# Transposes as two 64-row halves in two row tiles, beside 64-row scores, in a two-attention, two-expert-layer kernel on eight cores

## The chip, the cores and the metric

The kernel runs on all eight NeuronCores of one Trainium2 chip. Every core computes two of the sixteen sequences from input to output, with no exchange between cores. The time is device microseconds of the slowest core; the value given is the median of the runs.

## The reference

`x` is (16, 512, 128) in float32. Four sublayers follow each other, each with a residual and a layer norm ahead of it:

```python
x = x + attn_a(layernorm(x))   # 16 heads of 64, causal; attn_a returns its input + out @ Wo
x = x + ffn(layernorm(x))      # 8 experts of 128x128, top 2 of a softmax gate
x = x + attn_b(layernorm(x))   # 16 heads of 8, biases, scores * exp(-alpha * |i - j|) before softmax
x = x + ffn(layernorm(x))
```

Both attentions compute, per head, the scores (512x512), a softmax over the keys, and the product with the values. In the first, only keys up to the query count.

## The kernel before

A core's two sequences are its two lanes. `run` walks through time slots; lane 1 is OFFSET = 4 slots behind lane 0, and in each slot every engine does lane 0's part and then lane 1's, in this order in its own queue. A lane's slots are: 68 of the first attention (A), a tail with the projection and the expert layer, a head of the second attention (B) of `HEAD_SLOTS[B]` = 12, 68 slots of B, and a tail. Only where both lanes are in A does PE interleave them (`both_a`).

The unit of work of both attentions is one tile of 128 queries of one head, 64 units per lane. Softmax runs along the free dimension, and the product with the values needs keys on the partitions, so each unit is transposed on PE.

*A, step n of a lane.* PE computes the scores of unit n: 64 rows (a head's features, in the upper or lower half of the rows by the head's parity), 128 queries and 128, 256, 384 or 512 keys, in three float32r matmuls of high and low parts (L1098). As the lanes are one head apart, the two lanes' scores lie in different row halves. DVE adds the mask and takes the minimum (L825), ACT takes exponentials with their sum (L555), DVE inverts the sum (L816), POOL scales the rows (L419). LAG = 3 steps later PE transposes the unit, one to four matmuls against `ident` (L1113), and ACT copies the turned tile to `probs_t` (L547) one step after that. At n % 8 == 6 comes a block of values by probabilities of a pair of heads (L1078), kept by ACT (L534); at n % 4 == 0 the projection of the next query or key part (L970 to L972), kept by ACT (L526).

*B, step n of a lane.* PE computes scores of 128 queries and 512 keys in one float32r matmul over 128 rows (L1181): the 32 features-by-parts rows of four heads are stacked in `q_stack`, and `k_pad` holds the keys of one head with zeros in the rows of the other three. DVE multiplies with the decay and takes the maximum (L879), POOL subtracts (L428), PE transposes three steps later (L1192, four matmuls), ACT takes the exponential out of PSUM (L582). Every eight units PE multiplies values by probabilities (L1156), every sixteen it turns the sums of a quad of heads (L1164) and DVE normalises them (L858, L861).

*Where B's operands come from.* In B's head PE makes query and key (L1044, slot 6), ACT adds the biases (slot 7), DVE splits into high and low parts (L842, L844, slot 8) and signals `halves_ready`. SP, in one queue for both lanes, issues the transfers of `stack` (L357), four per lane and quad, sorted by `STACK_AT`. POOL's `pad_keys` (L409) then multiplies the stacked keys with a 0/1 column per head.

*Banks.* Each lane has three PSUM banks `R` that scores and turned tiles take in turn, and one bank `O`. A step's scores wait for an earlier step's copy out of the same bank:

```python
def scores_bank(l, n):
    return R[l][2 * n % len(R[l])]
def turned_bank(l, stage, m):
    return R[l][(2 * (m + LAG[stage]) + 1) % len(R[l])]
```

## Time and profile before

| | |
|---|---|
| median of 3 runs | 425.18 us (425.15 to 426.43) |
| the profiled execution | 425.79 us; span of its slowest core, 2: 423.8 us |
| spans of the eight cores | 420.7 to 423.8 us, granted clock 0.974 to 0.983 |
| PE busy | 383.0 us (90%), 2868 matmuls; weight loads 283.0 us (67%) |
| DVE, ACT, POOL busy | 248.0 (59%), 267.1 (63%), 196.2 us (46%) |
| chain that ended last, by engine | PE 72%, DVE 7%, ACT 7%, issue 6%, POOL 5% |

PE is TensorE's matmul, PEld its weight load, DVE VectorE, ACT ScalarE, POOL GpSimd, SP the engine that issues most transfers (SPq its queue). Busy times are unions of the recorded durations; a matmul's record ends with its latency, so records overlap, and the distance between starts tells more than the duration.

### The profile page before, as it was taken

To read this page: it belongs to the slowest core of one execution; us is meant where nothing else is said; L and a number is where in the kernel's file an instruction comes from. 1 tells how busy PE (TensorE), PEld (TensorE's weight loads), DVE (VectorE), ACT (ScalarE), POOL (GpSimd) and SP (SyncE) were. 2 spreads that over 40 slices of the span, in tenths; PEclk is the share of its full clock that TensorE was granted. 3 is DMA by queue.
4 is the path that set the end of the run, shared out by engine and by line. 5 is a ranking of instruction groups with operands and counts; after the bars stand their busy time and mean duration, and the time that the engine had idled before them with its cause. 6 is when DMAs were issued, how large, how long until landed. Compare 5 with 4: busy or idle time off the path is not lost.

```text
span 423.8 us, 9034 instructions; the slowest of 8 cores (420.7 to 423.8 us)
## 1 busy us (share of the span) xinstructions
PE 383.0 (90%) x2868; PEld 283.0 (67%) x2868; DVE 248.0 (59%) x985; ACT 267.1 (63%) x692; POOL 196.2 (46%) x315
## 2 busy tenths in 40 slices
PE   1599998999999999999899757999999999996996
PEld 1466665566656655666788735887787877864885
DVE  1866744543554445430358776877686776834684
ACT  1368987988888888884036432676575675662364
POOL 1623433433343434441000339999799798640000
PEclk9999999999999999999999996999999999998699
DMA  7710000000000000000000028203000000000001
GB/s 168 208 39 2 0 2 2 1 2 0 2 2 1 3 2 0 2 1 2 2 0 2 1 57 183 61 23 79 2 3 2 1 3 1 2 2 2 1 2 50
DMA packets 10990, 9.68 MB, mean 23 GB/s; under 512 B 2336, under 2 KB 8384, under 8 KB 10944
## 3 DMA queue, kind: packets, MB, share of 16 engines
q1 hardware_dynamic: 9600, 8.25, 8.0%
q10 hardware_dynamic: 1344, 0.85, 0.8%
q8 instruction: 24, 0.39, 0.4%
q14 instruction: 22, 0.18, 0.1%
HBM read 4.38 MB, written 0.52 MB: 12 GB/s over the span
## 4 chain that ended last, share of the span: by engine, by line
PE 72%; DVE 7%; ACT 7%; issue 6%; POOL 5%; DMA 2%; SPq 0%; DVEq 0%; POOLq 0%; ACTq 0%
PE R L1192 13%; PE O L1078 9%; PE R L1181 7%; PE R L1113 7%; PE O L1156 7%; PE R L1098 7%; ACT units L555 4%; PE O L970 3%; PE O L1143 3%; PE O L972 2%; PE O L971 2%; POOL units L419 2%; DMA tokens<-in 2%; PE O L1008 2%; PE R L970 2%
## 5 line engine op out<-in xcount | busy, mean ns | idle before, releaser
L419 POOL TENSOR_SCALAR units<-units,inverse_sum 128x128 f32<-128x128 f32 (+3 forms) x128 | 67.8, 535 | 107.7 <-DVE inverse_sum L816 107.7
L825 DVE CUSTOM_DVE_ANT_0 units<-R,causal 128x128 f32<-128x128 f32 (+3 forms) x128 | 61.3, 480 | 82.0 <-issue 71.2
L582 ACT ACTIVATE probs_t<-R 128x512 f32<-128x512 f32 x128 | 75.5, 600 | 51.9 <-PE R L1192 46.4
L879 DVE CUSTOM_DVE_ANT_0 units<-R,decay 128x512 f32<-128x512 f32 x128 | 85.6, 691 | 34.8 <-issue 29.7
L428 POOL TENSOR_SCALAR units<-units,max_b 128x512 f32<-128x512 f32 x128 | 87.7, 703 | 16.0 <-DVE max_b L879 15.7
L1192 PE MATMUL R<-ident,units 128*128 128x128 f32 x512 | 77.7, 275 | 1.8 <-DVE max_b L879 1.4
L555 ACT ACTIVATE units<-units,neg_max 128x128 f32<-128x128 f32 (+3 forms) x128 | 72.9, 570 | 5.0 <-DVE neg_max L825 5.0
L1192 PEld LDWEIGHTS R<-ident,units 128*128 128x128 f32 x512 | 63.2, 142 | 12.6 <-issue 4.4
L1181 PE MATMUL R<-k_pad,parts 128*128 128x512 f32 x128 | 62.2, 493 | 4.3 <-POOL k_pad L409 4.3
L547 ACT ACTIVATE probs_t<-R 128x128 f32<-128x128 f32 (+3 forms) x128 | 55.7, 440 | 4.3 <-PE R L1113 4.3
L1113 PE MATMUL R<-ident,units 128*128 128x128 f32 x320 | 53.8, 288 | 4.8 <-POOL units L419 2.7
L1098 PE MATMUL R<-k_pad,parts 64*128 64x384 f32 (+3 forms) x384 | 49.6, 350 | 1.7 <-ACT probs_t L547 1.6
L1113 PEld LDWEIGHTS R<-ident,units 128*128 128x128 f32 x320 | 33.8, 141 | 23.5 <-issue 10.9
L1098 PEld LDWEIGHTS R<-k_pad,parts 64*128 64x128 f32 x384 | 30.8, 187 | 16.7 <-issue 13.5
L384 POOL TENSOR_TENSOR rstd<-var_eps,minus_half 128x4 f32<-128x4 f32 x8 | 8.2, 1027 | 68.0 <-DVE var_eps L710 68.0
L1078 PE MATMUL O<-probs_t,tokens 128*64 128x512 f32 (+3 forms) x256 | 38.0, 439 | 0.0
L1181 PEld LDWEIGHTS R<-k_pad,parts 128*128 128x128 f32 x128 | 24.8, 197 | 10.7 <-issue 9.8
L1156 PE MATMUL O<-probs_t,heads_a 128*32 128x256 f32 x512 | 30.9, 382 | 0.0
L1078 PEld LDWEIGHTS O<-probs_t,tokens 128*64 128x64 f32 x256 | 17.0, 136 | 19.6 <-issue 16.7
L555 ACT ACTIVATION_READ_ACCUMULATOR units<-units,neg_max 128x1 f32 x128 | 26.3, 205 | 0.0
L409 POOL TENSOR_SCALAR k_pad<-parts,head_rows 128x512 fp32r<-128x512 f32 x32 | 22.3, 700 | 6.3 <-DMA parts<-heads_a 6.3
L534 ACT ACTIVATE heads_a<-O 128x512 f32<-128x512 f32 x16 | 9.6, 599 | 20.7 <-PE O L1078 20.7
(135 smaller groups left out, 557.9 us busy)
## 6 DMA issues: line engine op xcount, KB each, us to landing
parts<-heads_a SPq DMA_DIRECT2D x32, 128.0 KB, 2.4
heads_a<-in SPq DMA_DIRECT2D x2, 512.0 KB, 9.2
tokens<-in SPq DMA_DIRECT2D x2, 256.0 KB, 6.8
probs_t<-in ACTq DMA_DIRECT2D x2, 256.0 KB, 6.7
probs_t<-in SPq DMA_DIRECT2D x2, 256.0 KB, 9.4
wo_sb<-in SPq DMA_DIRECT2D x1, 512.0 KB, 10.6
out<-tokens SPq DMA_DIRECT2D x4, 128.0 KB, 1.9
decay<-in SPq DMA_DIRECT2D x1, 448.0 KB, 6.7
```

The source lines that it names most:

```text
L419: nc.gpsimd.tensor_scalar(probs_a[l][:, m % P_SLOTS[A], 0:cols], probs_a[l][:, m % P_SLOTS[A], 0:cols], inverse_sum[l][:, m:m + 1], 1.0, A ...
L428: nc.gpsimd.tensor_scalar(logits_b[l][:, m % P_SLOTS[B], :], logits_b[l][:, m % P_SLOTS[B], :], -1.0, max_b[l][:, m:m + 1], ALU.mult, ALU. ...
L555: nc.scalar.activation(probs_a[l][:, e % P_SLOTS[A], 0:cols], probs_a[l][:, e % P_SLOTS[A], 0:cols], ACT.Exp, scale=-1.0, bias=neg_max[l][ ...
L582: nc.scalar.activation(probs_tb[l][:, t // 2 % PT_SLOTS_B, :, P * (i % 2):P * (i % 2) + P], turned_bank(l, B, t)[:, :].rearrange("p (j q) ...
L825: nc.vector.tensor_tensor_reduce(out=probs_a[l][:, n % P_SLOTS[A], 0:cols], in0=scores_bank(l, n)[:, 0:cols], in1=causal[:, SEQ - cols:SEQ ...
L879: nc.vector.tensor_tensor_reduce(out=logits_b[l][:, e % P_SLOTS[B], :], in0=scores_bank(l, e)[:, :], in1=decay[:, first:first + SEQ], scal ...
L1078: mm = nc.tensor.matmul(O[l][DK * hh:DK * hh + DK, P * j:SEQ], v_a[l][:, j, DK * (h % V_HEADS):DK * (h % V_HEADS) + DK], probs_t[l][:, h % ...
L1098: mm = nc.tensor.matmul(scores_bank(l, n)[:, 0:cols], q[rows, slot, queries], k[rows, slot, 0:cols], start=(which == 0), stop=(which == 2))
L1113: mm = nc.tensor.transpose(turned_bank(l, A, m)[:, P * j:P * j + P], probs_a[l][:, m % P_SLOTS[A], P * j:P * j + P], ident[:, :])
L1156: mm = nc.tensor.matmul(O[l][ROW * hh:ROW * hh + ROW, HALF * half:HALF * half + HALF], v_b[l][:, j, QUAD * g + hh:QUAD * g + hh + 2, :].re ...
L1181: nc.tensor.matmul(scores_bank(l, n)[:, :], q_stack[l][:, g, P * i:P * i + P], k_pad[l][:, (QUAD * g + hh) % K_SLOTS, :], start=True, stop ...
L1192: mm = nc.tensor.transpose(turned_bank(l, B, m)[:, P * j:P * j + P], logits_b[l][:, m % P_SLOTS[B], P * j:P * j + P], ident[:, :])
```

## The change

Scores of B get 64 rows: `stack` puts two heads above each other in a tile, each with its 32 rows in its own half of 64, for queries and keys alike; the other 32 rows of each half hold zeros in the query tile, from one memset by POOL (`zero_rows`). `k_pad`, `pad_keys` and the constant `head_rows` leave; `parts` grows to ten slots. `stack` now issues 16 transfers of 8 partitions per lane and quad. B's head has 10 slots instead of 12.

Transposes are cut: rows 0 to 63 and rows 64 to 127 of a 128x128 tile are turned by two matmuls with 64 moving columns, in two row tiles, into two banks. In A the two halves alternate (`turn_in_turn`); in B the four halves of the row tile that the scores don't use come first, then the other four (`turn_halves`). Lane 1 takes each quad's heads in swapped order, so its scores lie in the other row half.

Banks: in A each lane has two banks for scores, and both lanes' turned halves share the other two. In B a lane has one bank for scores and two for the turned halves. The waits follow from this, and ACT's copies of A now wait for both lanes.

```diff
-PAD_FIRST_AT = 10
-PAD_AT = [11, 13, 15, 17]
-STACK_AT = [0, 5, 7, 23]
-HEAD_SLOTS = [8, PAD_FIRST_AT + 2]
+STACK_AT = [0, 5, 18, 34]
+HALF_P = P // 2
+HEAD_SLOTS = [8, 10]
...
+def head_at(l, place):
+    return place ^ l
...
-        parts = sbs("parts", [P, QUADS + 2, SEQ], f32r)
+        parts = sbs("parts", [P, 10, SEQ], f32r)
...
-        k_pad = sbs("k_pad", [P, K_SLOTS, SEQ], f32r)
+        k_hi, k_lo = [t[:, 6:8, :] for t in parts], [t[:, 8:10, :] for t in parts]
+        q_stack, k_stack = [t[:, 0:4, :] for t in parts], [t[:, 6:10, :] for t in parts]
...
-        R = [[pb(f"R{l}{n}") for n in range(3)] for l in LANES]
+        banks = [ctx.enter_context(nc.psum_tensor(f"R{l}", [P, 3, SEQ], f32)) for l in LANES]
+        R = [[t[:, n, :] for n in range(3)] for t in banks]
+        scores_a_banks = [[R[0][0], R[1][1]], [R[1][0], R[1][2]]]
...
+        def scores_bank(l, stage, n):
+            return R[l][0] if stage == B else scores_a_banks[l][n % 2]
+        def turned_a(l, blocks):
+            return banks[0][:, 1:3, SEQ // 2 * l:SEQ // 2 * l + HALF_P * blocks]
+        def turned_b(l):
+            return banks[l][:, 1:3, 0:HALF_P * TILES]
+        def turned_before(l, stage, at):
+            return min(max(at - OFFSET * l - LAG[stage], 0), UNITS)
...
             def stack(l, g):
                 if g == 0:
+                    sp.wait_ge(rows_zeroed[l], 1)
                     sp.wait_ge(halves_ready[l], 2)
                 if g >= 2:
-                    sp.wait_ge(k_padded[l], QUAD * (g - 1))
-                k_place = QUADS + g % 2
-                for r in range(REPS):
...
+                    sp.wait_ge(sb_done[l], 2 * GROUP * (g - 1))
+                for hh in range(QUAD):
+                    feats = slice(ROW * g + HD * hh, ROW * g + HD * hh + HD)
+                    tile = 2 * (g % 2) + hh // 2
+                    for r in range(REPS):
+                        first, q_half, k_half = HALF_P * (hh % 2) + HD * r, r // 2, 2 + r % 2
+                        sp.dma_start(parts[l][first:first + HD, tile:tile + 7:6, :].bitcast(f32),
+                                     qk_parts[l][feats, q_half:k_half + 1:k_half - q_half, :]).then_inc(stacked[l][g], 16)
...
+            def zero_rows(l):
+                pool.wait_ge(sa_done[l], UNITS)
+                nc.gpsimd.memset(q_stack[l][:, :, :].bitcast(f32), 0.0).then_inc(rows_zeroed[l], 1)
...
             def tail_a(l, k):
+                if k == 0:
+                    zero_rows(l)
...
+            def copy_turned(l, n, other):
                 t = n - LAG[A] - 1
                 if 0 <= t < UNITS:
                     h, i = unit_a(t)
                     act.wait_ge(ta_done[l], t + 1)
+                    if 0 <= other - LAG[A] - 1 < UNITS:
+                        act.wait_ge(ta_done[1 - l], other - LAG[A])
...
+            def both_a(n):
+                for l in LANES:
+                    copy_turned(l, n[l], n[1 - l])
+                for l in LANES:
+                    rest_a(l, n[l])
...
-                    if n >= LAG[A] + 2:
-                        pe.wait_ge(pta_ready[l], n - LAG[A] - 1)
-                    elif n >= len(R[l]):
-                        pe.wait_ge(max_ready[l], n - len(R[l]) + 1)
+                    if n == 0:
+                        pe.wait_ge(fused_split, FUSED_GROUPS)
+                    if n >= 2:
+                        pe.wait_ge(max_ready[l], n - 1)
...
+            def turn_halves(to, of, blocks, first):
+                for a, half in enumerate((first, 1 - first)):
+                    rows = slice(HALF_P * half, HALF_P * half + HALF_P)
+                    for j in range(blocks):
+                        mm = nc.tensor.transpose(to[:, half, HALF_P * j:HALF_P * j + HALF_P], of[rows, P * j:P * j + P], ident[rows, rows])
+                return mm
+            def turn_in_turn(to, of, blocks):
+                for j in range(blocks):
+                    for half in range(2):
+                        rows = slice(HALF_P * half, HALF_P * half + HALF_P)
+                        mm = nc.tensor.transpose(to[:, half, HALF_P * j:HALF_P * j + HALF_P], of[rows, P * j:P * j + P], ident[rows, rows])
+                return mm
+            def turn_a(n, lanes):
+                at = max(n[l] + OFFSET * l for l in lanes)
+                for l in LANES:
+                    if turned_before(l, A, at):
+                        pe.wait_ge(pta_ready[l], turned_before(l, A, at))
+                for l in lanes:
+                    m = n[l] - LAG[A]
                     i = unit_a(m)[1]
                     pe.wait_ge(norm_ready[l], m + 1)
...
+                    turn_in_turn(turned_a(l, i + 1), probs_a[l][:, m % P_SLOTS[A], :], i + 1).then_inc(ta_done[l], 1)
...
             def step_b(l, n):
...
-                        pe.wait_ge(stacked[l][g], REPS * 16)
-                    if n % (2 * GROUP) < GROUP and n % 2 == 0:
-                        pe.wait_ge(k_padded[l], QUAD * g + hh + 1)
-                    if n >= LAG[B] + 2:
-                        pe.wait_ge(ptb_ready[l], n - LAG[B] - 1)
-                    elif n >= len(R[l]):
-                        pe.wait_ge(decayed[l], n - len(R[l]) + 1)
...
+                        pe.wait_ge(stacked[l][g], QUAD * REPS * 16)
+                    if n >= 1:
+                        pe.wait_ge(decayed[l], n)
+                    first = 1 - hh % 2
+                    rows, tile = slice(HALF_P * (hh % 2), HALF_P * (hh % 2) + HALF_P), 2 * (g % 2) + hh // 2
+                    nc.tensor.matmul(scores_bank(l, B, n), q_stack[l][rows, tile, P * i:P * i + P], k_stack[l][rows, tile, :],
                                      start=True, stop=True).then_inc(sb_done[l], 1)
                 m = n - LAG[B]
                 if 0 <= m < UNITS:
                     pe.wait_ge(shifted[l], m + 1)
...
+                    if m >= 1:
+                        pe.wait_ge(ptb_ready[l], m)
+                    turn_halves(turned_b(l), logits_b[l][:, m % P_SLOTS[B], :], TILES, first).then_inc(tb_done[l], 1)
```

## Rows read from the trace of the kernel before

**Rows 1.** Busy us (x instructions) by stretch: PE, PEld, DVE, ACT, POOL, clock, DMA, GB/s.

```profile
55.21:183.66 128.45, 122.67 (x856) 78.97 (x856) 61.72 (x311) 109.33 (x335) 50.85 (x96) 1.00 0.01 1
265.05:370.53 105.48, 105.45 (x1003) 83.80 (x1002) 79.27 (x257) 68.21 (x118) 93.43 (x139) 1.00 0.08 17
```

**Rows 2.** Timeline of PE in B: start us, duration us, what.

```profile
300.18 0.48 PE L1181 MATMUL R<-k_pad,parts 128*128 128x512 f32 x1
...
300.85 0.48 PE L1181 MATMUL R<-k_pad,parts 128*128 128x512 f32 x1
...
302.37 1.93 PE L1156 MATMUL O<-probs_t,heads_a 128*32 128x256 f32 x32
304.24 0.50 PE L1181 MATMUL R<-k_pad,parts 128*128 128x512 f32 x1
...
305.36 0.48 PE L1181 MATMUL R<-k_pad,parts 128*128 128x512 f32 x1
```

**Rows 3.** Timeline of DVE in the same stretch; in brackets the idle time before.

```profile
300.16 0.69 DVE L879 CUSTOM_DVE_ANT_0 units<-R,decay 128x512 f32<-128x512 f32 x1
...
300.83 0.69 DVE L879 CUSTOM_DVE_ANT_0 units<-R,decay 128x512 f32<-128x512 f32 x1
...
304.91 0.69 DVE L879 CUSTOM_DVE_ANT_0 units<-R,decay 128x512 f32<-128x512 f32 x1 [2.03 <-issue]
...
306.33 0.68 DVE L879 CUSTOM_DVE_ANT_0 units<-R,decay 128x512 f32<-128x512 f32 x1
```

**Rows 4.** Timeline of ACT in A behind a values block.

```profile
110.42 0.60 ACT L534 ACTIVATE heads_a<-O 128x512 f32<-128x512 f32 x1 [0.67 <-PE O L1078]
111.56 0.28 ACT L547 ACTIVATE probs_t<-R 128x128 f32<-128x128 f32 x1 [0.54 <-PE R L1113]
112.17 0.73 ACT L555 ACTIVATE units<-units,neg_max 128x512 f32<-128x512 f32 x1 [0.33 <-DVE neg_max L825]
```

**Rows 5.** Weight loads of one burst of transposes, in three growing windows.

```profile
73.67 0.14 PEld L1113 LDWEIGHTS R<-ident,units 128*128 128x128 f32 x1 [0.25 <-issue]
73.67 0.20 PEld L1113 LDWEIGHTS R<-ident,units 128*128 128x128 f32 x2 [0.25 <-issue]
73.67 0.31 PEld L1113 LDWEIGHTS R<-ident,units 128*128 128x128 f32 x3 [0.25 <-issue]
```

**Rows 6.** A's scores of 128 columns, both lanes, in two row tiles.

```profile
111.56 0.55 PE L1098 MATMUL R<-k_pad,parts 64*128 64x128 f32 x6
```

**Rows 7.** The same for one lane in one row tile, and its weight loads.

```profile
24.61 0.55 PE L1098 MATMUL R<-k_pad,parts 64*128 64x128 f32 x3
24.61 0.18 PEld L1098 LDWEIGHTS R<-k_pad,parts 64*128 64x128 f32 x1 [0.37 <-DVE k_pad L696]
24.61 0.29 PEld L1098 LDWEIGHTS R<-k_pad,parts 64*128 64x128 f32 x2 [0.37 <-DVE k_pad L696]
```

**Rows 8.** SP's issues of one stack, and the time from issue to landing.

```profile
249.92 2.67 SPq L357 DMA_DIRECT2D parts<-heads_a  x4
...
DMA to landing us min/median/max: 2.3/2.4/3.5
```

**Rows 9.** SP's issues with 8 rows, and one with 128 rows (ns min/median/max).

```profile
15.86 1.44 SPq L337 DMA_DIRECT2D be_sb<-in  x4
...
L339 SPq DMA_DIRECT2D bk_sb<-in x1: 432/432/432, 17.7 to 17.7; - x1
```

**Rows 10.** Lane 1's query matmuls on PE, and DVE's last split of it.

```profile
248.31 1.10 PE L1044 MATMUL R<-probs_t,bq_sb 128*128 128x512 f32 x2 [0.78 <-ACT probs_t L503]
...
251.92 0.69 DVE L844 TENSOR_TENSOR heads_a<-probs_t,heads_a 128x512 fp32r<-128x512 f32 x1
```

**Rows 11.** PE at the start of B: lane 1's first scores and the next.

```profile
261.04 1.20 PE L1181 MATMUL R<-k_pad,parts 128*128 128x512 f32 x2
```

**Rows 12.** POOL at the end of A, and its memset in B's head.

```profile
194.58 0.59 POOL L419 TENSOR_SCALAR units<-units,inverse_sum 128x384 f32<-128x384 f32 x1 [3.82 <-DVE inverse_sum L816]
...
245.16 1.00 POOL L433 MEMSET heads_a<- 128x1088 f32 x1
```

More of the change, by code:

```diff
@@ L48 @@
 PT_SLOTS_B = 5
-K_SLOTS = QUAD
 V_ROW = ROW // 2
@@ L100, in unit_b @@
 def unit_b(n):
-    quad, half, head, tile = n // (2 * GROUP), n // GROUP % 2, n // 2 % QUAD, n % 2
-    return quad, head, 2 * half + tile
+    quad, half, place, tile = n // (2 * GROUP), n // GROUP % 2, n // 2 % QUAD, n % 2
+    return quad, place, 2 * half + tile
+def head_at(l, place):
+    return place ^ l
 def hybrid_kernel(nc, x, wq_t, wk_t, wv, wo, bwq_t, bbq, bwk_t, bbk, bwv_t, bbv, bwo_t, bbo, alpha,
@@ L239, in hybrid_kernel @@
         qkb_psum, qkb_plain, qkb_hi, halves_ready = sems("qkb_psum"), sems("qkb_plain"), sems("qkb_hi"), sems("halves_ready")
-        stacked, k_padded = [[sem(f"stacked{l}{g}") for g in range(QUADS)] for l in LANES], sems("k_padded")
+        stacked, rows_zeroed = [[sem(f"stacked{l}{g}") for g in range(QUADS)] for l in LANES], sems("rows_zeroed")
         values_zeroed, values_padded = sems("values_zeroed"), sems("values_padded")
@@ L661, in tail_b @@
                 mixture(l, B, k)
-            run(head_a, step_a, tail_a, head_b, step_b, tail_b)
+            run(head_a, step_a, tail_a, head_b, step_b, tail_b, both_a)
         @block.vector
@@ L878, in step_b @@
                     first = P * (TILES - 1 - i)
-                    nc.vector.tensor_tensor_reduce(out=logits_b[l][:, e % P_SLOTS[B], :], in0=scores_bank(l, e)[:, :], in1=decay[:, first:first + SEQ],
+                    nc.vector.tensor_tensor_reduce(out=logits_b[l][:, e % P_SLOTS[B], :], in0=scores_bank(l, B, e), in1=decay[:, first:first + SEQ],
                                                    scale=1.0, scalar=-3e38, op0=ALU.mult, op1=ALU.max,
@@ L1097, in scores_a @@
                         q, k = (q_lo if which == 2 else q_hi)[l], (k_lo if which == 1 else k_hi)[l]
-                        mm = nc.tensor.matmul(scores_bank(l, n)[:, 0:cols], q[rows, slot, queries], k[rows, slot, 0:cols], start=(which == 0), stop=(which == 2))
+                        mm = nc.tensor.matmul(scores_bank(l, A, n)[:, 0:cols], q[rows, slot, queries], k[rows, slot, 0:cols], start=(which == 0), stop=(which == 2))
                         if which == 2:
                             mm.then_inc(sa_done[l], 1)
-            def turn_a(l, n):
-                m = n - LAG[A]
-                if 0 <= m < UNITS:
+            def turn_halves(to, of, blocks, first):
[4 more added lines that the diff above has]
+                return mm
@@ L1123, in rest_a, with turning @@
                     values_by_probs_a(l, n // (2 * TILES) - 1)
+            def turning(l, n):
+                return [l] if 0 <= n - LAG[A] < UNITS else []
             def step_a(l, n):
                 scores_a([(l, n)] if n < UNITS else [])
-                turn_a(l, n)
+                if turning(l, n):
+                    turn_a({l: n}, [l])
                 rest_a(l, n)
@@ L1131, in both_a @@
                 scores_a([(l, n[l]) for l in LANES if n[l] < UNITS])
-                for l in LANES:
-                    turn_a(l, n[l])
+                if turning(0, n[0]) + turning(1, n[1]):
+                    turn_a(n, turning(0, n[0]) + turning(1, n[1]))
                 for l in LANES:
@@ L1273, in tail_b @@
                 mixture(l, B, k)
-            run(head_a, step_a, tail_a, head_b, full_step_b, tail_b, both_a)
+            run(head_a, step_a, tail_a, head_b, step_b, tail_b, both_a)
 def _constants():
```

86 lines of the change are left out of this document (21 added, 65 removed).

## The prediction, made before the change was run

> **What bounds the kernel now.** I read the spans of the cores first: they lie within 0.8%, so the slowest, whose trace is shown, stands for all. Its span is 423.8 us in an execution of 425.79 us; the sum below is made against that execution, 0.6 us above the median of 425.18 us. A difference of 0.3%, 1.3 us, is about what a measurement of this kernel can tell from no change.
>
> Then the busy times by stretch [rows 1]. Twelve cycles of four steps of the first attention (A) take 128.45 us, 10.70 us each; PE is busy 96% of it and ACT 85%. In the second (B), from 265 to 370 us, PE is never idle. PE looks like the bound of both, and what the change is worth hangs on who stands right behind it.
>
> In B that is DVE. One unit is a score matmul and four transposes, and score matmuls start 0.67 us apart [rows 2]. DVE's reductions start 0.67 us apart too, each 0.69 long, with no idle time [rows 3]. DVE is idle only behind PE's block of values by probabilities: 1.93 us of PE, 2.03 us of idle DVE [rows 2, 3], sixteen times. A faster PE cannot shorten the plain units of B.
>
> In A it is ACT. It is busy 109.33 / 12 = 9.1 us of each cycle [rows 1], and most of its 1.6 us of idle time lies right behind the values block, in three pieces of 0.67, 0.54 and 0.33 us [rows 4].
>
> **The change, part by part.**
>
> *A half transpose.* Is a transpose's time its 128 moving columns or its weight load? Where a burst of transposes begins on an idle PE, the second load starts 0.06 us after the first (busy time 0.14 becomes 0.20), and the third 0.11 us after that (0.31) [rows 5]. The second needed only the first load to be done, the third also the first matmul. So a load takes at most 0.06 us and a matmul of 128 moving columns 0.11. A half moves 64 columns: 0.06 us, load and matmul alike. Row tiles run side by side: six 64-row scores of 128 columns, alternating between two tiles, occupy 0.55 us, as do three in one tile [rows 6, 7]. So a pair of alternating halves is taken at 0.06 us against 0.11 for the whole.
>
> The Trainium skill ("TensorE: Matmul & The Clock Gate", section "LDWEIGHTS (loading the stationary operand)") has a load take its columns at 1.2 GHz whatever the rows, 107 ns for 128 columns. For scores, whose loads in one tile start 0.11 us apart (0.18 becomes 0.29), the trace agrees [rows 7]; for transposes, 0.06 apart, it does not [rows 5]. By that rule a half costs as much as a whole; that is a rival below.
>
> *A.* 20 transposes a cycle become 20 pairs, 20 x 0.05 = 1.0 us less for PE in each of 16 cycles. Against it stands a new order: the turned tiles have one buffer per lane, in two banks that both lanes share, so PE may turn a step only when ACT has copied both lanes of the step before, and ACT's copies wait for both lanes. ACT's own work stays 9.1 us a cycle. Of its idle time the 0.33 (scores, DVE, then the first exponential) and some 0.5 of the rest hang on PE's block and the 512-column scores, which are unchanged: 9.1 + 0.8 = 9.9 us, 0.8 below today. Bounds of the gain: 0, the new waits eating it, and 1.0 x 16 = 16 us. I take half of the 0.8, 0.4 a cycle, as a chain so full rarely closes all gaps: **-6.4 us**. ACT's copies read two banks in pieces of 64 columns now; I take today's duration, as they already write in pieces.
>
> *Start of B.* Two things meet here. First, the stack transfers go from 4 to 16 per lane and quad, all issued in order by SP. Four issues take 2.67 us, 0.64 apart, and land 2.4 us after issue [rows 8]. A new one has 16 rows of 2 KB instead of 64. Bounds of the spacing: 0.36 (four transfers of 8 rows take 1.44 us; with 128 rows one issue lasts 0.43) [rows 9] and 0.64, no cheaper. By its rows it is nearer to the first, the strided pair and the longer row add something: 0.42.
>
> Second, the head of B shrinks from 12 slots to 10. With lane 1 four slots behind, lane 0's first scores, which stood beside lane 1's slot 8, now stand beside slot 6, ahead of lane 1's query and key matmuls. Today these start at 248.31, lane 1's halves are ready at 251.92 + 0.69 = 252.6 [rows 10], while lane 0's transfers are under way, and SP goes straight on. Now PE holds them behind a wait for lane 0's 16 transfers: landed at 249.92 + 15 x 0.42 + 2.4 = 258.6, scores, lane 1's matmuls from about 258.9, halves 4.3 us later as today, 1.3 more because lane 0's second scores and two reductions are queued ahead of the splits on PE and DVE, and some 1.2 because PE comes from a long idle stretch at half its clock: 265.7. Only then can SP issue lane 1's stack: 15 x 0.42 + 2.4 = 8.7 us, so lane 1's first scores are at 274.4 instead of 261.04 [rows 11]: **+13.4 us**. PE's queue is in order, so lane 0 waits there too, at its fifth step. Bounds: spacing 0.36 and full clock, 249.9 + 7.8 + 0.3 + 5.6 + 7.8 = 271.4, +10.4; spacing 0.64, 281, +20. POOL's padding of keys leaves; its gain is inside these numbers, and later it filled POOL's idle time. The later quads are hidden: lane 0's second quad is issued by 281, and needed twelve steps after 274, past 291; third and fourth have 16 steps. The memset of the q rows, 2048 columns, at 1.00 us for 1088, is about 1.9 us; it falls where POOL waits 3.82 us for DVE at the end of A [rows 12]: nothing, and +1.9 without that cover.
>
> *Plain units of B.* Scores have one bank per lane now, so a lane's next scores wait for DVE. The loop: DVE 0.69; a hand-over to PE of 0.05, an estimate (the one from matmul to DVE, 304.74 to 304.91, is 0.17); and 0.67 from PE's start at 304.24 to DVE's at 304.91 [rows 2, 3]: 1.41 us for a lane, where two DVE units take 1.34. A unit costs 0.71 instead of 0.67, 0.035 x 112 units = **+3.9 us**; bounds 0 (caught up) and +8 (0.07). PE is not the bound: eight halves at 0.06, the scores beside the first four, 0.5 us; if scores and halves don't overlap, 0.21 more, the same 0.71. The turning loop has one buffer too: halves 0.5, hand-over 0.17, ACT 0.60 as for another copy of 512 columns [rows 4], 0.05: 1.3 us, it fits.
>
> *Values blocks of B.* They still stop DVE, but the transposes issued ahead of them are shorter, by 0.15 of 2.03: 16 x 0.15 = **-2.4 us**.
>
> *Turned quads.* Six times PE has 0.44 us more between two scores (304.24 to 305.36 against 0.67) and DVE 0.75 more for the normalisation (304.91 to 306.33) [rows 2, 3]. Today PE may run ahead over three banks and part overlaps, I take 0.6; with one bank DVE's 0.75 and 0.3 of PE's add up: 0.45 x 6 = **+2.7 us**, bounds 0 and +3.5.
>
> *End.* Lane 1's last four units are alone in the loop of 1.41 us. Against 0.67 that is 3.0; part lies beside lane 0's tail, I take **+1.5 us** (0 to 3). The swapped head order and the small load that leaves cost nothing: no work is added and nothing waits for it.
>
> Sum: -6.4 + 13.4 + 3.9 - 2.4 + 2.7 + 1.5 = +12.7; 425.8 + 12.7 = 438.5, less 0.6 to the median: **438 us**.
>
> **The rivals.**
>
> *A pays in full.* If ACT doesn't hold A back, 16 us come back instead of 6.4: 438 - 9.6 = **428 us**. For it: PE's 96%. Against it: ACT's 9.1 of 10.70.
>
> *ACT's gaps close.* Today a step's scores wait until ACT has copied an older step out of the same three banks; with banks of their own they no longer do. If that, not PE's work, is what opens ACT's gaps, the cycle falls to ACT's 9.1: 1.6 x 16 = 26 us, 438 - 19.2 = **419 us**. It decides once a cycle is below 9.5 us. Against it: the gaps lie behind PE's values block, which stays.
>
> *A half costs a whole.* If the load sets 0.11 us per half, as in scores, A gains nothing, and a unit of B, whose halves come four and four in one tile, costs 8 x 0.11 = 0.9 us against 0.67: 0.22 x 112 = +25; A's 6.4 are lost and the loop's 3.9 covered: 438 + 25 + 6.4 - 3.9 = **466 us**. The loads 0.06 apart speak against it [rows 5]. The page cited above would have it so.
>
> *Dear issues.* At 0.64 us an issue the start of B costs 20: **445 us**. For it: an issue with 128 rows lasts 0.43 us at 512 B a row [rows 9], so the fixed part may count.
>
> **How the numbers follow.** Forecast 0.47 (own range 431 to 444), A pays in full 0.22, ACT's gaps close 0.13, a half costs a whole 0.08, dear issues 0.10. The range, 420 to 449, leaves out the 466 and half of the 419. Faster: the 0.13 and 0.03 of the one before, 0.16. Same: 0.05 of that one. Slower: the rest, 0.79.
>
> **What would show it.** Halves 0.06 apart in one tile, pairs 0.06 apart in A; A's cycle near 10.3 us; in B lane 1's query matmuls behind lane 0's first scores near 259, and SP's second burst of 16 issues beginning some 5 to 7 us after that; lane 1's first scores near 274; DVE's starts 0.71 apart, and gaps of 1.9 us still there. The prediction is wrong if A's cycle falls below 10 us, if halves are 0.11 apart, if an issue is not cheaper for fewer rows, or if DVE's period in B stays 0.67.

## The result: 466.8 us, 9.7% slower

The changed kernel takes 466.81 us (466.00 to 467.16, 4 runs) against 425.43 us beside it: the ratio is 1.097, with a 95% interval of 1.094 to 1.099. Where a part of the chip was disturbed in some executions of a kernel (of e1, e5, e6, e7, e10 and e14 below), the ratio leaves them out and the median doesn't, but for e1 and e14, whose times are those of the undisturbed executions alone. The forecast was slower, and 438 us; the time lies 29 us above it and 18 us above the range.

I first followed single instructions through both profiled executions. Each row of this table is the start of one instruction in microseconds, the median of the eight cores (for a step of A the last of its three score products); the experiments below are read in the same way.

| start of | before | changed | added since the row above | forecast |
|---|---|---|---|---|
| lane 0's 61st step of A | 175.0 | 175.9 | +0.9 | |
| the projection behind A | 196.2 | 201.0 | +4.0 | |
| lane 0's query matmul of B | 242.5 | 247.9 | +0.6 | -6.4 (so far) |
| lane 0's first scores of B | 254.6 | 268.2 | +8.1 | |
| lane 1's first scores of B | 260.2 | 290.3 | +16.5 | +13.4 (two rows) |
| lane 1's last scores of B | 376.4 | 412.3 | +5.9 | +4.2 |
| end of the span | 421.9 | 462.0 | +4.2 | +1.5 |

So two terms carry the miss: A, +5.4 where -6.4 was forecast (11.8 us), and the start of B, +24.6 where +13.4 was (11.2 us).

**A.** The first row holds eleven of the twelve cycles that [rows 1] show for the kernel before; the others are the start of B (to lane 0's first scores, then to lane 1's), the steps behind it, and B's steady part. The columns are those of [rows 1]; all fences of the changed kernel are of its slowest core unless another is named.

```profile
55.18:173.79 118.61, 102.16 (x1004) 68.55 (x1003) 57.34 (x287) 102.59 (x309) 46.29 (x88) 0.99 0.01 2
251.00:271.00 20.00, 4.96 (x16) 2.95 (x16) 5.87 (x15) 1.97 (x3) 3.53 (x4) 0.60 0.15 26
271.00:293.00 22.00, 8.73 (x33) 4.76 (x34) 6.45 (x15) 2.57 (x4) 3.47 (x5) 0.58 0.14 25
293.00:306.00 13.00, 12.53 (x111) 11.05 (x111) 9.53 (x28) 6.40 (x11) 8.94 (x13) 0.50 0.25 46
306.00:402.00 96.00, 89.37 (x1293) 69.63 (x1294) 68.05 (x221) 59.39 (x105) 66.77 (x98) 0.98 0.16 29
```

The same eleven cycles in the kernel before:

```profile
55.21:173.60 118.39, 113.19 (x785) 72.45 (x785) 57.51 (x287) 101.38 (x310) 46.65 (x88) 1.00 0.01 1
```

Eleven cycles take 118.61 us, 10.78 each, against 10.76: no shorter, though PE is busy 102.16 / 11 = 9.3 us of each and no longer 113.19 / 11 = 10.3. What took the work's place stands in the waits of PE and ACT in that stretch (us in total, times, longest). First the changed kernel:

```profile
PE R L1126 <- ACT probs_t L542: 9.1, 18, 1.3
PE R L1126 <- POOL units L423: 6.1, 15, 0.6
```

```profile
ACT probs_t L542 <- PE R L1126: 7.3, 18, 0.5
ACT heads_a L529 <- PE O L1088: 5.0, 7, 1.9
```

Then the kernel before, PE and ACT:

```profile
PE R L1098 <- ACT probs_t L547: 1.0, 2, 0.7
ACT probs_t L547 <- PE R L1113: 2.2, 4, 0.5
```

PE stands for ACT's copies, and ACT's copies for PE's halves.

**The start of B.** SP's queue issues lane 0's stack, then stands until lane 1's halves are ready (start, duration, what):

```profile
257.74 11.76 SPq L370 DMA_DIRECT2D parts<-heads_a  x16
...
279.58 21.07 SPq L370 DMA_DIRECT2D parts<-heads_a  x29
```

Sixteen issues in 11.76 us are 0.73 us from one to the next, 0.685 each (all 128: 685/686/1537 ns, least, median and most). PE's timeline of the same place (in brackets the idle time before):

```profile
271.33 0.76 PE L1215 MATMUL R<-parts 64*128 64x512 f32 x1 [15.32 <-DMA parts<-heads_a]
272.03 2.08 PE L1054 MATMUL R<-probs_t,bq_sb 128*128 128x512 f32 x2
...
293.03 0.79 PE L1215 MATMUL R<-parts 64*128 64x512 f32 x2 [9.90 <-DMA parts<-heads_a]
```

The order is the forecast one: lane 1's query matmuls stand behind lane 0's first scores. Only the durations are larger.

**The body of B.** PE, the weight loads of one unit's halves, and DVE:

```profile
344.35 0.49 PE L1215 MATMUL R<-parts 64*128 64x512 f32 x1
...
345.17 0.50 PE L1215 MATMUL R<-parts 64*128 64x512 f32 x1
345.27 0.64 PE L1118 MATMUL R<-ident,units 64*128 64x64 f32 x8
345.78 0.49 PE L1215 MATMUL R<-parts 64*128 64x512 f32 x1
```

```profile
344.42 0.53 PEld L1118 LDWEIGHTS R<-ident,units 64*128 64x128 f32 x8
```

```profile
343.60 0.69 DVE L889 CUSTOM_DVE_ANT_0 units<-R,decay 128x512 f32<-128x512 f32 x1
344.21 0.08 DVE L889 DVE_READ_ACCUMULATOR2_ANT max_b<- 128x1 f32 x1
344.42 0.69 DVE L889 CUSTOM_DVE_ANT_0 units<-R,decay 128x512 f32<-128x512 f32 x1
345.04 0.08 DVE L889 DVE_READ_ACCUMULATOR2_ANT max_b<- 128x1 f32 x1
345.04 0.69 DVE L889 CUSTOM_DVE_ANT_0 units<-R,decay 128x512 f32<-128x512 f32 x1
```

The halves start behind the scores by 0.10 us and run beside them. Eight loads take 0.53 us with the last one's own 0.14, so they start (0.53 - 0.14) / 7 = 0.056 us apart. A lane's reductions start 1.44 us apart (343.60, 345.04), a unit 0.72: the loop of 1.41 us that was forecast, against 0.67 in [rows 3].

### The profile page after: what moved, and what is told of

It is laid out like the page before. It is cut to its first block and busy times, and to the rows that moved or that the text cites. A ratio compares the mean times of both kernels' runs of the same rounds, so it can differ in the third digit from the quotient of the medians.

```text
span 464.2 us, 10744 instructions; the slowest of 8 cores (458.3 to 464.2 us)
## 1 busy us (share of the span) xinstructions
PE 376.2 (81%) x3700; PEld 280.5 (60%) x3700; DVE 248.2 (53%) x985; ACT 268.9 (58%) x692; POOL 178.3 (38%) x285
## 5 line engine op out<-in xcount | busy, mean ns | idle before, releaser
L1215 PE MATMUL R<-parts 64*128 64x512 f32 x128 | 66.0, 540 | 36.6 <-DMA parts<-heads_a 25.2
L1118 PE MATMUL R<-ident,units 64*128 64x64 f32 x1024 | 81.9, 236 | 1.5 <-ACT probs_t L592 1.5
L1118 PEld LDWEIGHTS R<-ident,units 64*128 64x128 f32 x1024 | 69.5, 147 | 3.8 <-issue 3.2
L1126 PE MATMUL R<-ident,units 64*128 64x64 f32 x640 | 40.1, 237 | 22.6 <-ACT probs_t L542 13.4
L1215 PEld LDWEIGHTS R<-parts 64*128 64x128 f32 x128 | 25.1, 198 | 52.2 <-issue 34.3
L542 ACT ACTIVATE probs_t<-R 128x128 f32<-128x128 f32 (+3 forms) x128 | 49.1, 435 | 12.8 <-PE R L1126 12.8
L1126 PEld LDWEIGHTS R<-ident,units 64*128 64x128 f32 x640 | 31.1, 144 | 35.6 <-ACT probs_t L542 20.7
L1109 PE MATMUL R<-parts 64*128 64x384 f32 (+3 forms) x384 | 49.8, 351 | 0.5 <-DVE neg_max L835 0.3
L1088 PE MATMUL O<-probs_t,tokens 128*64 128x512 f32 (+3 forms) x256 | 42.4, 477 | 0.0
L1109 PEld LDWEIGHTS R<-parts 64*128 64x128 f32 x384 | 31.5, 190 | 11.4 <-issue 7.9
L1187 PE MATMUL O<-probs_t,heads_a 128*32 128x256 f32 x512 | 33.4, 405 | 0.0
L1187 PEld LDWEIGHTS O<-probs_t,heads_a 128*32 128x32 f32 x512 | 15.8, 116 | 11.2 <-issue 2.5
L826 DVE RECIPROCAL inverse_sum<-row_sum 128x1 f32<-128x1 f32 x128 | 20.1, 157 | 3.4 <-ACT units L555 3.1
```

Source lines behind the costliest of these rows:

```text
L1088: mm = nc.tensor.matmul(O[l][DK * hh:DK * hh + DK, P * j:SEQ], v_a[l][:, j, DK * (h % V_HEADS):DK * (h % V_HEADS) + DK], probs_t[l][:, h % ...
L1109: mm = nc.tensor.matmul(scores_bank(l, A, n)[:, 0:cols], q[rows, slot, queries], k[rows, slot, 0:cols], start=(which == 0), stop=(which == 2))
L1118: mm = nc.tensor.transpose(to[:, half, HALF_P * j:HALF_P * j + HALF_P], of[rows, P * j:P * j + P], ident[rows, rows])
L1126: mm = nc.tensor.transpose(to[:, half, HALF_P * j:HALF_P * j + HALF_P], of[rows, P * j:P * j + P], ident[rows, rows])
L1187: mm = nc.tensor.matmul(O[l][ROW * hh:ROW * hh + ROW, HALF * half:HALF * half + HALF], v_b[l][:, j, QUAD * g + hh:QUAD * g + hh + 2, :].re ...
L1215: nc.tensor.matmul(scores_bank(l, B, n), q_stack[l][rows, tile, P * i:P * i + P], k_stack[l][rows, tile, :], start=True, stop=True).then_i ...
```

## The experiments

Fourteen kernels. Times are medians; the kernel before, run beside them, took 425.2 to 426.2 us.

| kernel | us | ratio to before (95%) |
|---|---|---|
| e1_slots12 | 457 (by its ratio) | 1.074 (1.069 to 1.078) |
| e2_old_a | 462.5 | 1.085 (1.081 to 1.089) |
| e3_new_a | 432.6 | 1.017 (1.012 to 1.021) |
| e4_two_products | 421.9 | 0.990 (0.987 to 0.993) |
| e5_two_queues | 449.3 | 1.055 (1.051 to 1.060) |
| e6_halves_twice | 435.5 | 1.023 (1.020 to 1.027) |
| e7_own_banks | 455.4 | 1.069 (1.063 to 1.075) |
| e8_halves_old_stack | 452.7 | 1.065 (1.062 to 1.067) |
| e9_whole_unlocked | 433.6 | 1.019 (1.016 to 1.022) |
| e10_sixteen_rows | 429.2 | 1.007 (1.005 to 1.010) |
| e11_one_row_apart | 515.4 | 1.210 (1.206 to 1.214) |
| e12_best | 442.2 | 1.038 (1.035 to 1.040) |
| e13_kept_busy | 442.2 | 1.038 (1.036 to 1.040) |
| e14_same_order | 443.4 (two executions) | 1.041 (no interval) |

### The order of the queues: e1_slots12

```
-HEAD_SLOTS = [8, 10]
+HEAD_SLOTS = [8, 12]
```

> The changed kernel with the head of B back at 12 slots, everything else as changed. Theory (queue order and issue cost add up): lane 1's query and key matmuls stand ahead of lane 0's first scores again, so its halves are ready by about 260.4 (252.6 in the kernel before, plus the 7.8 us that lane 0's query matmul is late), while SP still issues lane 0's 16 transfers (257.7 to 269.4). Lane 1's 16 follow at once at 0.73 us each, to 281.1, and land 2.3 us later: lane 1's first scores near 283.4 instead of 293.0, 9.6 us less, 457 us in all. Rival (SP's issues alone set the start of B, the slots nothing): within 1.4 us of the changed kernel's 466.8, lane 1's scores at 293. Rival (the clock of an idle PE costs the most): lane 1's scores near 283, but the time falls by under 5 us because the half clock lasts as long.

As the theory has it. Lane 0's first scores stay where they were (268.3 as median of the cores), lane 1's come at 280.0 instead of 290.3, 11.7 us behind lane 0's: just 16 issues of 0.73 us. The two slots fewer cost 10 us of the 24.6, and the time falls by as much, so the rival that the lower clock takes most of it back is out.

### A and B apart: e2_old_a and e3_new_a

e2 puts the old functions of A back into the changed kernel, e3 puts the changed ones into the kernel before. The core of e2:

```
-        return R[l][0] if stage == B else scores_a_banks[l][n % 2]
+        return R[l][0] if stage == B else R[l][2 * n % len(R[l])]
...
-                    turn_in_turn(turned_a(l, i + 1), probs_a[l][:, m % P_SLOTS[A], :], i + 1).then_inc(ta_done[l], 1)
+                    for j in range(i + 1):
+                        mm = nc.tensor.transpose(turned_whole(l, m)[:, P * j:P * j + P], probs_a[l][:, m % P_SLOTS[A], P * j:P * j + P], ident[:, :])
+                    mm.then_inc(ta_done[l], 1)
```

> The changed kernel with A as before: whole transposes of 128 columns in three rotating banks, PE's and ACT's waits on their own lane only; B as changed. Theory (the new A saves nothing where it is steady and loses at its end): lane 0's query matmul of B starts 7.8 us earlier, 243.3 instead of 251.1, and the rest is unchanged: 459 us. Rival (the new A is a gain, or costs nothing, and the 7.8 us come from the FFN's clock or from this core): within 1.4 us of 466.8 or above it.

> The kernel before with the changed A alone: halves in row tiles into two banks shared by both lanes, one buffer, ACT waiting for both lanes; B, its key padding and its stack transfers as before. Theory: the same 7.8 us by the first query matmul of B, 425.4 + 7.8 = 433 us; A's steady cycle 10.7 to 10.8 us though PE is busy 1.0 us a cycle less. Rival (the halves give A what I forecast and something of B takes it away): 419 to 424 us. Rival (no difference by itself): within 1.3 us of 425.4.

The changed A costs 4.3 us one way and 6.8 us the other (432.64 - 425.83; the whole interval of its ratio lies above 1); the first number of the theory was too high because the slowest core of the changed kernel was late by 7.8 us and the median core by 5.4. With the old A the query matmul is back at 242.65 (before 242.50). The new A is a loss, by itself.

### Was PE the bound of A? e4_two_products

```
-                for which in range(3):
+                for which in range(2):
...
-                        mm = nc.tensor.matmul(... start=(which == 0), stop=(which == 2))
+                        mm = nc.tensor.matmul(... start=(which == 0), stop=(which == 1))
```

> The kernel before with the third of A's three score products (low part of the queries by high part of the keys) left out, so that PE has less to do in every step and nobody else anything: three products take 35.1 us of PE in twelve cycles, so a third is 1.0 us a cycle, 15.6 us over A, as much as the halves save. Theory (ACT's chain, not PE, sets A's cycle): within 2 us of 425.4, the cycle stays near 10.7. Rival (PE was the bound, and only the changed kernel's shared buffer ate the gain of the halves): about 410 us, a cycle near 9.7.

Between the two: 3.9 us, and A's cycle falls from 10.73 to 10.35 us. Eleven cycles of it:

```profile
57.50:171.35 113.85, 105.69 (x695) 65.45 (x693) 57.41 (x288) 99.64 (x306) 46.36 (x88) 1.00 0.01 1
```

The count of 1.0 us a cycle (15.6 us over A) was too high: PE is busy 105.69 / 11 = 9.6 us of a cycle here and 10.3 in the kernel before, 0.7 less. Of that 0.7 the cycle gives back 0.4; over the whole of A the projection starts 4.4 us earlier (191.8 for 196.2), of some 11 us taken from PE. So PE's 96% was in part cover for ACT: PE isn't the bound alone, as the rival has it, nor is ACT, as the theory has it. About half of what PE is spared reaches the end of A, and the rest turns into PE's idle time. ACT's waits in that kernel are short ones, and the longest sum hangs on PE's values block:

```profile
ACT heads_a L534 <- PE O L1078: 9.3, 10, 1.5
ACT units L555 <- DVE neg_max L825: 1.7, 5, 0.3
```

### What the new A costs: e6, e7, e9

> The kernel before with the changed A alone (as e3_new_a), but every half transpose of A is issued twice into the same place, so that PE has as much to do again as with whole transposes, and a bit more. Theory 1 (A ends later because PE, with less to do, is granted a lower clock near its end, from 173 us on): the granted clock stays near 1.0 to the last steps, A's steady cycle stays within 0.1 of 10.75 us, and 4 to 5 us of e3_new_a's 432.6 come back: 428. Theory 2 (the wait for both lanes' copies and halves costs it, and the clock is only a sign of that): doubling the halves lengthens just the locked chain, no time comes back, 433 to 440.

```
-                for j in range(blocks):
+                for j in [j for j in range(blocks) for _ in range(2)]:
                     for half in range(2):
```

> The kernel before with halves in A, but every lane turns into two banks of its own (one bank left for its scores), PE's and ACT's waits on their own lane, and ACT's copy and exponential of a lane together as before. Theory (ACT's chain sets A's cycle, the lock of the two lanes costs what else there was to gain): as with the third product left out (e4_two_products, 0.3 us a cycle), so 421 to 425. Rival (the lock costs nothing, A's end does): within 1.5 us of e3_new_a's 432.6. Rival (without the lock the halves pay in full, 1.0 us a cycle): 410 to 415.

```
-        scores_a_banks = [[R[0][0], R[1][1]], [R[1][0], R[1][2]]]
+        scores_a_banks = [[R[0][0]] * 2, [R[1][0]] * 2]
...
-            return banks[0][:, 1:3, SEQ // 2 * l:SEQ // 2 * l + HALF_P * blocks]
+            return banks[l][:, 1:3, 0:HALF_P * blocks]
```

> The kernel before with the changed A's banks (two of scores per lane, turned steps apart from them) but whole transposes, lane 0's into one of the two turned banks and lane 1's into the other, so that no wait ties the lanes together; ACT's copy and exponential of a lane stand together as before. PE has as much to do as before, and each lane one turned buffer. Theory (tying the lanes together costs A its last steps): the projection behind A starts near 196 us as before instead of 202, the time is within 1.5 us of the kernel before's 425.4. Rival (one turned buffer instead of three rotating banks costs it): 430 to 433, as e3_new_a's 432.6.

```
-            return banks[0][:, 1:3, SEQ // 2 * l:SEQ // 2 * l + HALF_P * blocks]
+            return banks[0][:, 1 + l, 0:P * blocks]
...
-                    if 0 <= other - LAG[A] - 1 < UNITS:
-                        act.wait_ge(ta_done[1 - l], other - LAG[A])
```

Starts in A in microseconds, medians of eight cores:

| | before | e3 | e9 (whole, one buffer each) | e6 (halves twice) | e7 (own banks) |
|---|---|---|---|---|---|
| cycle, steps 17 to 61 | 10.73 | 10.76 | 11.12 | 11.08 | 11.79 |
| lane 1's last scores | 192.2 | 196.8 | 198.0 | 199.3 | 217.9 |
| projection | 196.2 | 202.0 | 203.5 | 205.0 | 223.0 |

e9 refutes its theory: without any wait between the lanes and with whole transposes A ends 7.3 us later. What it keeps of the change is the one buffer for turned steps: PE may turn a step only when ACT has copied the last one, where three rotating banks let it run ahead. PE's waits there say so:

```profile
PE R L1131 <- ACT probs_t L557: 7.0, 10, 2.4
```

The halves then earn back 0.36 us a cycle (e9 to e3), 4 us in the steady part; e6, which takes PE's saving away again, loses 0.32. Behind lane 1's step 61 e3 needs 15.5 us to the projection, e6 14.8, e9 12.7 and the kernel before 10.7; tying the lanes together is what e3 and e6 have there and e9 hasn't. A lower clock isn't needed for a late end: in the same stretch, on the same core, e3 has a clock of 0.74 and e6 of 1.00, and e6 still needs 4.1 us more than the kernel before. What the clock adds in e3 isn't shown, as e6 also has twice the halves to do. First e3, then e6:

```profile
176.00:196.00 20.00, 17.02 (x134) 10.09 (x135) 5.61 (x29) 13.17 (x41) 6.66 (x13) 0.74 0.00 2
```

```profile
176.00:196.00 20.00, 16.74 (x245) 13.01 (x243) 7.59 (x41) 15.00 (x46) 7.96 (x15) 1.00 0.01 2
```

e7 misses all its forecasts. Its lanes are free of each other, but each has one bank for scores, and PE stands 24 us in 129 for DVE's reduction of the step before:

```profile
PE R L1124 <- DVE neg_max L849: 24.0, 21, 1.6
```

The wait alone between the lanes, with halves and two banks of scores each, wasn't tried: PE would then write a bank from which ACT reads. The Trainium skill ("PSUM — Partial Sum Buffer", section "PSUM bank collisions raise a hardware error") counts two engines in one bank as a collision even at different addresses; no run here shows it. So how much the tie costs by itself, near 3 us by the difference of e3 and e9 behind step 61, is argued, not shown.

### The price of an issue: e5, e10, e11

> The changed kernel with 12 head slots (as e1_slots12) and, for each lane's first quad alone, 8 of the 16 stack transfers issued by ACT's queue instead of SP's, where ACT has nothing to do; the other quads stay with SP. Theory (the time is SP's 0.73 us per issue, one behind the other): lane 0's first scores 8 x 0.73 = 5.8 us earlier than in e1_slots12, which stand 20.3 us behind its query matmul, so 14.4; lane 1's another 5.8 us behind instead of 11.7. Together 11.7 us less than e1_slots12: 445 to 446 us. Rival (the queues share what takes the 0.73 us, so issues of both take turns): issues of one queue 1.46 us apart, no gain, about 457. Rival (ACT's time is missed elsewhere): lane 1's halves come up to 5.8 us later, 451.

```
+                heads = range(QUAD // 2) if g == 0 else range(QUAD)
...
-                for hh in range(QUAD):
+                for hh in heads:
...
+            def stack_rest(l):
+                act.wait_ge(rows_zeroed[l], 1)
+                act.wait_ge(halves_ready[l], 2)
+                for hh in range(QUAD // 2, QUAD):
...
+                        act.dma_start(parts[l][first:first + HD, hh // 2:hh // 2 + 7:6, :].bitcast(f32),
```

The gain is 8 us, not 11.7: lane 0's first scores stand 15.9 us behind its query matmul (14.4 expected), lane 1's 7.6 behind them (5.8). Both queues go on at nearly their own pace at once, first SP, then ACT, so they don't share what takes the time:

```profile
257.80 5.33 SPq L371 DMA_DIRECT2D parts<-heads_a  x7
```

```profile
258.92 4.82 ACTq L494 DMA_DIRECT2D parts<-heads_a  x6
```

> The kernel before with each stack transfer of 32 rows split into two of 16 rows, 8 issues per lane and quad instead of 4, nothing else. Theory (the price of an issue doesn't fall with its rows, 0.64 to 0.73 us from one to the next): lane 0's first scores 2.6 to 2.9 us later, lane 1's another 2.6 to 2.9: 430.6 to 431.2 us. Rival (an issue costs by its rows, so two halves cost as much as one whole): within 1.3 us of 425.4.

```
-                    rows, q_half, k_half = slice(ROW * r, ROW * r + ROW), r // 2, 2 + r % 2
...
+                    for part in range(2):
+                        first, feat = ROW * r + ROW // 2 * part, ROW * g + ROW // 2 * part
```

> The kernel e1_slots12 with the query row and the key row of each stack transfer issued apart: 32 issues of 8 rows of 2 KB per lane and quad instead of 16 of 8 pairs. Theory (an issue costs 0.6 to 0.7 us whatever it moves): a stack takes SP 20 to 22 us, eight of them 165 us or more, SP can no longer keep up with 16 steps of both lanes, PE waits for it at every quad: 500 to 520 us. Rival (the pair is what is dear, a plain transfer of 8 rows costs 0.36 us): 457, as e1_slots12.

```
-                        sp.dma_start(parts[l][first:first + HD, tile:tile + 7:6, :].bitcast(f32),
...
+                        for to, half in ((tile, q_half), (tile + 6, k_half)):
+                            sp.dma_start(parts[l][first:first + HD, to, :].bitcast(f32), qk_parts[l][feats, half, :]).then_inc(stacked[l][g], 16)
```

SP's issues in e10 and in e11, ns least/median/most:

```profile
L359 SPq DMA_DIRECT2D parts<-heads_a x64: 585/593/1613, 248.3 to 297.4; - x64
```

```profile
L371 SPq DMA_DIRECT2D parts<-heads_a x256: 624/624/1267, 255.3 to 427.9; - x128
```

An issue takes 597 ns with 32 rows of two pieces of 2 KB, 593 with 16, 685 with 8, and 624 with 8 rows of one piece. What it moves changes by a factor of eight and the price by 15%, and the smallest are not the cheapest. e11 comes out as its theory has it: PE waits 65 us for the stack. e10 costs 3.0 us, half of what its theory has: lane 0's four issues more put its first scores 2.4 us later behind its query matmul on the median core (14.5 us instead of 12.1), but lane 1's follow 5.6 us behind them as in the kernel before, so there something other than SP's issues sets that distance.

The Trainium skill ("DMA: Bandwidth & Descriptors", section "Anatomy of one DMA — SWDGE (gpsimd) path") puts a sequencer's dispatch of one DMA at about 50 ns and the making of its descriptors at a small, variable time, for GpSimd's path. No run here issues on that path; an issue on SP's queue holds it 593 to 685 ns by the medians above.

### The body of B by itself: e8_halves_old_stack

> The kernel before with the halves and one bank of scores in B alone: the stack transfers, the padded keys and full-height scores stay, the head has its 12 slots, A is as before. It prices the body of B by itself. Theory: B's scores 0.71 to 0.72 us apart and the last steps 1.9 us longer, as in the changed kernel (there lane 1's first to last scores take 122.0 instead of 116.2 us, of which some 2 are the half clock at its start), with nothing at the start: 425.8 + 4 + 2 = 432 us. Rival (the scores must lie beside the halves, which they do only in 64 rows): 0.75 us a unit, another 4.5 us, 436. Rival (the body costs nothing, all is the start): within 1.3 us of 425.8.

```
-                    nc.tensor.matmul(scores_bank(l, n)[:, :], q_stack[l][:, g, P * i:P * i + P], k_pad[l][:, (QUAD * g + hh) % K_SLOTS, :],
+                    nc.tensor.matmul(R[l][0], q_stack[l][:, g, P * i:P * i + P], k_pad[l][:, (QUAD * g + hh) % K_SLOTS, :],
...
+                    turn_halves(turned_b(l), logits_b[l][:, m % P_SLOTS[B], :], TILES, 0).then_inc(tb_done[l], 1)
```

Far above all three: 27 us slower. PE's timeline on one core:

```profile
322.73 0.49 PE L1193 MATMUL R<-k_pad,parts 128*128 128x512 f32 x1
323.15 0.47 PE L1113 MATMUL R<-ident,units 64*128 64x64 f32 x8
323.64 0.49 PE L1193 MATMUL R<-k_pad,parts 128*128 128x512 f32 x1
324.06 0.47 PE L1113 MATMUL R<-ident,units 64*128 64x64 f32 x8
324.47 0.50 PE L1193 MATMUL R<-k_pad,parts 128*128 128x512 f32 x1
```

Scores start 0.87 us apart on a PE that is busy 74.91 of 75 us at full clock. The halves wait 0.42 us behind full-height scores, where in the kernel before whole transposes wait 0.33 (scores at 304.24, transposes at 304.57), and in the changed kernel halves 0.10 behind scores of 64 rows. The Trainium skill ("TensorEngine Tiling (Array Packing)", section "Key Properties") says that a change of tiling mode drains the engine; the trace agrees. 0.2 us for 128 units are 26 us. So the two parts of the change belong together: beside full-height scores a unit costs PE 0.2 us more than with whole transposes, beside scores of 64 rows 0.06 less (0.61 against 0.67), and even that B can't use, as DVE's loop sets its pace. My bound of 0.71 us was for scores of 64 rows that don't overlap with the halves; no run has that case, as in the changed kernel they overlap.

### The parts together, and the clock: e12, e13, e14

e12 is e2's A with e5's slots and queues.

> The best of what is known so far with the changed B: A as before, 12 head slots, the first quads' transfers over two queues. Theory (the parts add up): e5_two_queues's 449.3 less the 4.3 us that the old A gave in e2_old_a: 445 us, still 20 above the kernel before. Rival (the lower clock that follows the waiting takes part of it back): 447 to 449. Rival (the old A gives its full 5.4 us back, and ACT is freer at the end of A): 443.

442.2 us, below even the second rival: the best with the changed B, and still 16 us above the kernel before. No version tried that computes everything beats that one.

> The kernel e12_best with work added that nobody needs: while PE waits at the start of B it transposes the identity into a bank that is free, 90 times before lane 0's first scores, 8 times behind each of its next three and 10 times before lane 1's. Theory (the half clock behind the waits for the stack costs time of its own: in e12_best the granted clock is 0.50 from 259 to 280 us and lane 1's first 16 steps take 32.1 us, in the kernel before 28.3): the clock is near 1.0 from lane 1's first scores on, the 16 steps take 29 to 30 us, 439 to 440 us in all instead of 442.2. Rival (DVE's loop sets these steps at either clock): within 1.3 us of 442.2. Rival (the added work is in the way): above 443.5.

```
+            def busy(times):
+                for _ in range(times):
+                    nc.tensor.transpose(R[1][2][:, 0:P], ident[:, :], ident[:, :])
...
+                    busy(10 if l else 90)
+                elif l == 0 and n < OFFSET:
+                    busy(8)
```

The time is the same as e12's. But the added work reached its aim on one core of eight only, and that core answers the question. From 268 to 280 us, core 0 and core 2:

```profile
268.00:280.00 12.00, 10.65 (x133) 8.60 (x135) 10.06 (x31) 7.33 (x13) 10.24 (x15) 1.00 0.30 46
```

```profile
268.00:280.00 12.00, 11.18 (x110) 9.94 (x109) 9.59 (x28) 6.37 (x11) 9.11 (x14) 0.62 0.31 46
```

Core 0, at a clock of 1.00, takes 28.4 us for lane 1's first 16 steps, as long as the kernel before; the others, at 0.62 to 0.73, take 30.8 to 32.2. e12's cores line up with them: two, at 0.77 in the same stretch, take 30.0 us, and six, at 0.50, take 31.8 to 33.1. So the lower clock behind the waits costs 2.4 to 3.8 us of its own, and the rival that DVE's loop sets these steps at either clock is out. Core 0 also ends 4.8 us before the next. The added work delayed the first scores by 1.5 us and the time goes by the slowest core, so nothing came of it.

> The kernel e12_best with lane 1 taking the heads of a quad in the same order as lane 0, so that both lanes' scores of a slot stand in the same 64 rows and start their halves in the same other 64. My prediction costed the swapped order at nothing, with nothing to gain from it either: within 1.3 us of e12_best's 442.2. Rival (the swap is what lets lane 1's scores run beside the last halves of lane 0, four at 0.06 us): up to 0.2 us a unit more on PE, of which DVE's loop hides a part, 448 to 465.

```
 def head_at(l, place):
-    return place ^ l
+    return place
```

Its two undisturbed executions, 443.0 and 443.9 us, lie 1.2 us above e12's 442.2 in the mean, within what the theory allows and below the rival's 448 to 465. In the profiled one, of 443.0 us, lane 1's first to last scores take 122.0 us and in e12 121.7. So the swapped order gains about 1 us at most; two executions can't tell that from nothing.

## Why the prediction was wrong

The sign, the queue order and the pace of B were right; the size was not. Two steps carry the miss: the new order of A, bounded at no cost, and the spacing of SP's issues, set too small. By its own steps:

- **A half costs 0.06 us.** Right: 0.056, again not the 107 ns of the Trainium skill's rule for loads ("TensorE: Matmul & The Clock Gate", section "LDWEIGHTS (loading the stationary operand)"). That the time lands on the 466 us of the rival "a half costs a whole" is chance; its mechanism isn't there.
- **A, -6.4 us. Wrong, and the first failed step.** The halves do give PE what was forecast ((113.19 - 102.16) / 11 = 1.0 us of busy time less a cycle), and from e9 to e3 they shorten the cycle by 0.36 us, 0.4 forecast. I saw the new order and gave it a bound of 0, "the new waits eating it", as if it could eat no more than the gain. It could: with one turned buffer A is 7.3 us longer (e9) before a half is saved. The edit that I took for a condition of the gain was a cost of its own, and the term needed a bound below zero.
- **The rivals that let A pay** (428 and 419 us, together 0.35) are out by e3, where the new A alone costs 6.8 us. e4 says that the first would not have come in full without that cost either: of 0.7 us less on PE a cycle keeps 0.4.
- **Start of B, +13.4 us: the mechanism right, the size short by 11.2.** The mis-sized term is the spacing of issues, 0.42 us; it is 0.73, outside my bounds of 0.36 to 0.64. Thirty steps of 0.31 us are 9.3 us. My upper end was the price of an issue with four times the rows, which I took for a ceiling; an issue is not cheaper for fewer rows, which I had named as a sign of being wrong. The rival "dear issues" had the cause and, at 0.64, too small a price. Another 1.2 us stand in lane 1's head: 8.3 us from lane 0's scores to SP's next issue (271.33 to 279.58, at a mean granted clock of 0.71), where 7.1 was forecast with the low clock in it.
- **The two slots**, as forecast: 10 us (e1).
- **Body of B, +4.2 us**: +5.9. The steady pace is right (0.72 a unit). Some 3 us are the lower clock in the first 16 steps (32.4 us against 28.3; e13's core 0, at full clock, needs 28.4), which I hadn't priced; the blocks and turned quads were thus a little cheaper than forecast (DVE's idle time behind one block is 1.83 us, forecast 1.88).
- **End, +1.5 us**: +4.2, and the mechanism is another. I priced lane 1's last units by their loop. Its last quad's heads are turned 14.1 us behind its last scores, before 12.3. But on cores 3 and 6 of the changed kernel it is 12.5, so the loop is worth 0.3 us, and the rest is the clock. These rows are the stretch on core 3 and on core 4, with the same work in both (records of single matmuls can be missing):

```profile
411.50:424.04 12.54, 8.59 (x118) 5.74 (x118) 4.19 (x22) 4.08 (x7) 2.04 (x3) 1.00 0.00 1
```

```profile
411.24:426.94 15.70, 11.74 (x117) 6.86 (x118) 4.20 (x22) 4.07 (x7) 2.04 (x3) 0.78 0.01 2
```

  From there to the end it is the clock again: 32.9 us where its mean is 0.88 in the first 14 us (five cores of the kernel before, core 0 of e13), and 34.3 to 35.8 where it is 0.63 to 0.76 (the other three cores of the kernel before, all eight of the changed one). Why it is granted so differently there stays open.
- **Swapped heads for nothing**: not contradicted; within 1.2 us (e14).

## What to carry to other kernels

When a change splits an engine's work and pays for it with banks, price the lost run-ahead by itself, on the kernel without the saving: here one buffer in place of three cost more than the halves saved. Count DMA issues, not bytes: at 0.6 to 0.7 us each on one queue, 16 small ones in front of a stage are 12 us in which everything stands. And an engine that is 96% busy is the bound only as far as somebody waits for it; taking work from it in a trial (e4) prices that before the change is made: here about half came back.

## What the runs showed of the hardware

- An issue holds SP's queue 0.59 to 0.69 us (medians) for 8 to 64 pieces of 2 KB; 8 pairs were the dearest. ACT's queue goes on at nearly the same pace beside it (6 in 4.82 us and 7 in 5.33, e5). The issues of 8 rows of 512 B in [rows 9] are 0.36 us apart; what makes that difference is open.
- Full-height scores and 64-row transposes in turn cost 0.87 us a unit; full-height work alone takes 0.67, 64-row work alone 0.61 (345.17 to 345.78 above).
- After PE's waits of 15 and 10 us the granted clock was 0.50 through 13 us of nearly full work, and the eight cores of one execution differed in when it came back (e12: 0.50 on six and 0.77 on two from 268 to 280 us).
- The same work behind lane 1's last scores took 12.54 us at a clock of 1.00 and 15.70 at a mean of 0.78, on two cores of one execution.
